# Graph attention in fp32: the small transposes move from the matmul engine to 32x32 turns on VectorE and copies on ScalarE

**Profile.** How to read it: one execution, slowest core, us unless ns; L and a number is a source line. 1 busy time by engine, 2 the same in 40 slices (tenths; PEclk the granted TensorE clock), 3 DMA queues, 4 the chain that set the end, 5 groups by cost and what they waited for, 6 DMA issues and landing times.

```text
span 580.3 us, 9029 instructions
## 1 busy us (share of the span) xinstructions
PE 565.7 (97%) x2831; PEld 478.1 (82%) x2831; DVE 435.4 (75%) x994; ACT 343.5 (59%) x674; POOL 179.8 (31%) x188
## 2 busy tenths in 40 slices
PE   8999999999999999999999999999999999999974
PEld 7888888888888888888888888888888888878853
DVE  4734768787787779777777888778777978867785
ACT  5544456657665656667565665666565565755534
POOL 1121415060431505051331506042241506041253
PEclk9999999999999999999999999999999999999996
DMA  8970707335192735517182634608283632510223
GB/s 291 188 105 1 73 0 73 145 44 128 49 127 90 90 127 64 154 25 121 71 127 90 72 145 49 155 20 137 72 105 112 72 145 38 126 54 1 75 90 127
DMA packets 152246, 54.79 MB, mean 94 GB/s; under 512 B 133796, under 2 KB 133796, under 8 KB 152228
## 3 DMA queue, kind: packets, MB, share of 16 engines
q1 hardware_dynamic: 152064, 54.54, 45.9%
q10 hardware_dynamic: 164, 0.03, 0.0%
HBM read 37.78 MB, written 16.78 MB: 94 GB/s over the span
## 4 chain that ended last, share of the span: by engine, by line
PE 92%; DVE 3%; DMA 2%; ACT 1%; POOL 1%; issue 0%; SPq 0%; POOLq 0%; DVEq 0%
PE ring L1113 66%; PE p_banks L1028 12%; PE o_bank L1028 7%; PE turn_bank L1142 2%; PE turn_bank L1028 2%; PE ring L1050 1%; PE turn_bank L1154 1%; DMA scalars<-in_L_gnn_log_sigma_dram 1%; DMA x_res<-in_L_gnn_W_lang_dram 1%; POOL rstd L368 0%; DVE k_sb L830 0%; PE ring L1269 0%; DVE p_sb L755 0%; DVE x_res L844 0%; ACT p_sb L491 0%
## 5 line engine op out<-in xcount | busy, mean ns | idle before, releaser
L1113 PE MATMUL ring<-xt_hi,tri_lo 128*128 128x512 f32 x320 | 124.6, 389 | 0.0
L1113 PE MATMUL ring<-xt_hi,tri_hi 128*128 128x512 f32 x320 | 124.5, 389 | 0.0
L1113 PE MATMUL ring<-xt_pair,tri_hi 128*128 128x512 f32 x320 | 124.5, 389 | 0.0
L360 POOL TENSOR_TENSOR p_mix<-p_sb,p_far 64x256 f32<-64x256 f32 x64 | 46.9, 732 | 248.8 <-ACT p_far L498 246.3
L670 DVE TENSOR_TENSOR y_both<-ring,y_both 128x512 fp32r<-128x512 f32 x128 | 86.7, 689 | 41.5 <-ACT y_both L432 34.3
L348 POOL TENSOR_TENSOR xt_pair<-xt_raw,xt_hi 128x512 fp32r<-128x512 f32 x64 | 88.4, 1393 | 68.3 <-ACT xt_hi L468 66.2
L1113 PE MATMUL ring<-wvo_hi,xt_hi 128*128 128x512 f32 x256 | 102.7, 401 | 0.0
L1113 PE MATMUL ring<-wvo_hi,xt_pair 128*128 128x512 f32 x256 | 100.3, 392 | 0.0
L1113 PE MATMUL ring<-wvo_lo,xt_hi 128*128 128x512 f32 x256 | 100.2, 391 | 0.0
L432 ACT CAST y_both<-ring 128x512 fp32r<-128x512 f32 x128 | 73.3, 583 | 36.3 <-PE ring L1113 35.9
L432 ACT CAST u_hi<-ring 128x512 fp32r<-128x512 f32 x64 | 37.4, 584 | 82.7 <-PE ring L1113 82.6
(11 more groups left out here) (153 smaller groups left out, 821.6 us busy)
## 6 DMA issues: line engine op xcount, KB each, us to landing
x_in<-in_x_dram SPq DMA_DIRECT2D x64, 256.0 KB, 6.0
x_res<-in_x_dram SPq DMA_DIRECT2D x16, 1024.0 KB, 5.1
out_dram<-x_res SPq DMA_DIRECT2D x64, 256.0 KB, 2.0
x_res<-in_L_gnn_W_lang_dram SPq DMA_DIRECT2D x4, 256.0 KB, 3.9
x_in<-in_L_gnn_W_O_dram SPq DMA_DIRECT2D x4, 256.0 KB, 5.5
x_res<-in_L_gnn_W_grav_dram SPq DMA_DIRECT2D x4, 256.0 KB, 6.2
xt_raw<-in_L_gnn_W_V_dram SPq DMA_DIRECT2D x4, 256.0 KB, 6.7
mask<-in_adj_dram ACTq DMA_DIRECT2D x2, 16.0 KB, 5.5
```

The source lines that it names most:

```text
L360: nc.gpsimd.tensor_tensor(p_mix[rows, pair], p_sb[rows, pair, :, :, h, :], p_far[rows, pair], ALU.add).then_inc(mix_ready, 1)
L1113: done = nc.tensor.matmul(dst[:], lhs_t, rhs, start=m == 0, stop=m == len(terms) - 1)
```

**Starting point.**

| what | value |
|---|---|
| time, median of 3 | 581.86 us (581.64 to 581.9) |
| the profiled execution | 582.06 us, of which the traced span is 580.3 us |
| PE busy | 565.7 us (97%), 2831 matmuls |
| DVE busy | 435.4 us (75%) |
| ACT busy | 343.5 us (59%) |
| POOL busy | 179.8 us (31%) |
| chain that ended last, by engine | PE 92%, DVE 3%, DMA 2%, ACT 1%, POOL 1% |
| of it: PE on turn_bank | L1142 2%, L1028 2%, L1154 1% |

**Computes.**

```python
z_l, z_g, v = h @ W_lang.T, h @ W_grav.T, h @ W_V.T
zn = z_l / maximum(norm(z_l), EPS)
A_l = maximum(zn @ zn.T, 0) * not_eye
d2 = maximum(sq + sq.T - 2 * z_g @ z_g.T, 0)       # sq: row sums of z_g**2
A_g = exp(-d2 / (2 * sigma**2)) * not_eye
K_l, K_g = (A * mask / maximum((A * mask).sum(-1), EPS) for A in (A_l, A_g))
K = w_l * K_l + (1 - w_l) * K_g
out = layernorm(h + (K @ v) @ W_O.T)
```

**Change tried.** P's halves are turned by DVE in 32x32 blocks, which leaves the two off-diagonal blocks of each 64x64 matrix in the wrong partitions; ACT copies those across, four copies of 32 partitions by 128 elements each for a pair of tiles, and as many for the norm rows and for K. The norms are taken from P's diagonal before the transpose, so that the squared norms of the second kind are subtracted once and no row broadcast of them is needed. PE loses its transposes and the row products. The bank that they used becomes a second bank for K u. The order of the work on ACT, DVE and POOL is changed; POOL makes two low parts of x ahead of each addition of P. The wind-down is reordered in the same manner (not shown).

```diff
-        O_BANKS = {A: (o_bank, p_bank[0], p_bank[1], o_bank), B_: (ring[0], p_bank[0], p_bank[1], o_bank)}
+        O_BANKS = {A: (o_bank[0], o_bank[1], p_bank[0], p_bank[1]), B_: (ring[0], ring[1], o_bank[0], o_bank[1])}
 
         def o_bank_of(g, t, winding):
-            return O_BANKS[g][t] if winding and g in O_BANKS else o_bank
+            return O_BANKS[g][t] if winding and g in O_BANKS else o_bank[t % 2]
+
+        def crossings(dst, src):
+
+            for h in range(2):
+                first, second = slice(h * N, h * N + SQ), slice(h * N + SQ, h * N + 2 * SQ)
+                yield dst[first, :, SQ:N], src[second, :, 0:SQ]
+                yield dst[second, :, 0:SQ], src[first, :, SQ:N]
...
+            def cross_p(i, pair):
+
+                act.wait_ge(p_turned_ready, PAIRS * i + pair + 1)
+                once, twice = (p_turned[:, pair, s].rearrange("p (x m) -> p x m", m=N) for s in range(2))
+                for dst, src in crossings(twice, once):
+                    done = nc.scalar.copy(dst, src)
+                done.then_inc(p_crossed, 1)
+
+            def cross_rows(g):
+                act.wait_ge(rows_turned, g + 1)
+                for h in range(2):
+                    first, second = slice(h * N, h * N + SQ), slice(h * N + SQ, h * N + 2 * SQ)
+                    nc.scalar.copy(inv_rows[first, :, SQ:N], inv_rows[second, :, SQ:N])
+                    done = nc.scalar.copy(inv_rows[second, :, 0:SQ], inv_rows[first, :, 0:SQ])
+                done.then_inc(rows_ready, 1)
...
+            def cross_k(g):
+                act.wait_ge(k_turned_ready, g + 1)
+                for dst, src in crossings(k_turned[:, 1], k_turned[:, 0]):
+                    done = nc.scalar.copy(dst, src)
+                done.then_inc(k_crossed, 1)
 
             def kernel_hi(g):
-                act.wait_ge(kt_ready, g + 1)
-                nc.scalar.copy(kt_hi[:].rearrange("p t n -> p (t n)"), turn_bank[:]).then_inc(kt_hi_done, 1)
+                act.wait_ge(k_crossed, g + 1)
+                for h in range(2):
+                    rows = slice(h * N, (h + 1) * N)
+                    done = nc.scalar.copy(kt_hi[rows, :, rows], k_turned[rows, 1])
+                done.then_inc(kt_hi_done, 1)
...
+                if finish:
+                    cross_p(i - 1, 1)
                 pair_up(i, parity, 0)
                 pair_up(i, parity, 1)
+                if finish:
+                    cross_rows(i - 1)
                 take("y", LANG, 3)
                 close_tile(0)
                 take("y", LANG, 0)
                 take("y", GRAV, 0)
+                if finish:
+                    exponential(i - 1)
                 close_tile(1)
                 take("y", GRAV, 3)
                 close_tile(2)
                 take("y", LANG, 2)
-                if finish:
-                    exponential(i - 1)
                 close_tile(3)
                 take("y", GRAV, 2)
                 pair_up(i, parity, 2)
+                if finish:
+                    cross_k(i - 1)
                 take("y", LANG, 1)
                 pair_up(i, parity, 3)
+                if finish:
+                    kernel_hi(i - 1)
                 take("y", GRAV, 1)
                 take("u", 0)
+                transposed_hi(i + 1, 1 - parity, 0)
+                transposed_hi(i + 1, 1 - parity, 1)
                 copy_p(i, 0, finish)
-                if finish:
-                    kernel_hi(i - 1)
+                transposed_hi(i + 1, 1 - parity, 2)
                 move_p(i, 0)
+                transposed_hi(i + 1, 1 - parity, 3)
                 take("u", 1)
-                transposed_hi(i + 1, 1 - parity, 0)
                 if finish:
                     squares(i - 1, 1 - parity, 0)
                 copy_p(i, 1, finish)
-                transposed_hi(i + 1, 1 - parity, 1)
+                if finish:
+                    squares(i - 1, 1 - parity, 1)
                 move_p(i, 1)
-                if finish:
-                    squares(i - 1, 1 - parity, 1)
-                transposed_hi(i + 1, 1 - parity, 2)
+                cross_p(i, 0)
                 take("u", 2)
                 if finish:
                     squares(i - 1, 1 - parity, 2)
-                transposed_hi(i + 1, 1 - parity, 3)
+                    squares(i - 1, 1 - parity, 3)
                 take("u", 3)
...
-            def add_transposed(i, pair):
-
-                dve.wait_ge(pt_ready, PAIRS * i + pair + 1)
+            def turn_p(i, pair):
+
+                after = stage(diag_step, DIAG, PAIRS * i + pair)
+                tiles = slice(2 * pair, 2 * pair + 2)
+                whole = p_mix[:, pair].rearrange("p a k m -> p (a k m)")
                 dve.wait_ge(mix_ready, 2 * (PAIRS * i + pair + 1))
-                turned = turn_bank[:].rearrange("p (a k s n) -> p s a k n", a=2, k=2, s=2)
-                nc.vector.tensor_add(p_mix[:, pair], turned[:, 0], p_mix[:, pair]).then_inc(mix_added, 1)
-                dve.wait_ge(mix_added, PAIRS * i + pair + 1)
+                after(nc.vector.tensor_mul(
+                    diag.rearrange("p (x m) -> p x m", m=N), p_mix[:, pair].rearrange("p a k m -> p (a k) m"),
+                    eye2[:].unsqueeze(1).to_broadcast([P, 4, N])))
+                after(nc.vector.reduce_sum(half_sq[:, :, tiles].rearrange("p k a -> p a k"),
+                                           diag.rearrange("p (a k m) -> p a k m", a=2, k=2), AX_X))
+                if pair:
+                    nc.vector.tensor_scalar(sq_clamped[:], half_sq[:, LANG, :], 2.0, EPS * EPS, ALU.mult,
+                                            ALU.max).then_inc(sq_ready, 1)
+                after(nc.vector.tensor_sub(
+                    p_mix[:, pair, :, GRAV, :], p_mix[:, pair, :, GRAV, :],
+                    half_sq[:, GRAV, tiles].unsqueeze(2).to_broadcast([P, 2, N])))
+                nc.vector.transpose(p_turned[:, pair, 0], whole)
+                nc.vector.transpose(p_turned[:, pair, 1], whole).then_inc(p_turned_ready, 1)
+
+            def add_turned(i, pair):
+
+                dve.wait_ge(p_crossed, PAIRS * i + pair + 1)
                 nc.vector.tensor_add(
-                    s_sb[:, :, 2 * pair:2 * pair + 2, :].rearrange("p k a m -> p a k m"), turned[:, 1],
-                    p_mix[:, pair]).then_inc(s_ready, 1)
-
-            def norms(i):
-
-                after = stage(norms_step, NORMS, i)
-                dve.wait_ge(s_ready, PAIRS * (i + 1))
-                after(nc.vector.tensor_mul(
-                    sdiag[:].rearrange("p k t m -> p (k t) m"), s_sb[:].rearrange("p k t m -> p (k t) m"),
-                    eye2[:].unsqueeze(1).to_broadcast([P, 2 * T, N])))
-                after(nc.vector.reduce_sum(sq[:].rearrange("p k t -> p (k t)"),
-                                           sdiag[:].rearrange("p k t m -> p (k t) m"), AX_X))
-                nc.vector.tensor_scalar_max(sq_clamped[:], sq[:, 0, :], EPS * EPS).then_inc(sq_ready, 1)
+                    s_sb[:, :, 2 * pair:2 * pair + 2, :].rearrange("p k a m -> p a k m"), p_mix[:, pair],
+                    p_turned[:, pair, 1].rearrange("p (a k m) -> p a k m", a=2, k=2)).then_inc(s_ready, 1)
 
             def spread_norms(i):
 
-                after = stage(vec_hi_step, SPREAD, i)
-
-                def on_diagonals(dst, v):
-                    return nc.vector.tensor_mul(
-                        dst[:].rearrange("p k t m -> p (k t) m"), eye2[:].unsqueeze(1).to_broadcast([P, 2 * T, N]),
-                        v[:].rearrange("p k t -> p (k t)").unsqueeze(2).to_broadcast([P, 2 * T, N]))
-
-                after(nc.vector.tensor_copy(vec[:, 1, :], sq[:, 1, :]))
                 dve.wait_ge(inv_norm_ready, i + 1)
-                after(nc.vector.tensor_copy(vec_hi[:], vec[:]))
-                nc.vector.tensor_sub(vec_lo[:], vec[:], vec_hi[:]).then_inc(vec_lo_ready, 1)
-                on_diagonals(dvec_hi, vec)
-                dve.wait_ge(vec_lo_ready, i + 1)
-                on_diagonals(dvec_lo, vec_lo).then_inc(dvec_ready, 1)
-                nc.vector.tensor_scalar(numer[:, 0, :], vec[:, 0, :], w_lang_gate, None, ALU.mult)
+                nc.vector.transpose(inv_rows[:], inv_norm[:].unsqueeze(2).to_broadcast([P, T, N])).then_inc(rows_turned, 1)
+                nc.vector.tensor_scalar(numer[:, 0, :], inv_norm[:], w_lang_gate, None, ALU.mult)
 
             flat = att[:].rearrange("p k t m -> p (k t) m")
 
             def distances(g, after):
+                dve.wait_ge(s_ready, PAIRS * (g + 1))
+                nc.vector.tensor_scalar_min(att[:, 1], s_sb[:, 1], 0.0).then_inc(dist_ready, 1)
                 dve.wait_ge(rows_ready, g + 1)
-                rows = turn_bank[:].rearrange("p (k t m) -> p k t m", k=2, t=T)
-
                 after(nc.vector.scalar_tensor_tensor(
-                    att[:, 1], s_sb[:, 1], -2.0, rows[:, 1], ALU.mult, ALU.add))
-                after(nc.vector.tensor_add(
```

(227 more changed lines are left out.)

127 lines of the change are left out of this document (54 added, 73 removed).

**Outcome.** Change in run time: +9.7%.

The changed kernel takes 638.27 us (median of 4, 637.86 to 639.25) beside 581.75 us for the kernel before (median of 4, 580.84 to 581.9). The ratio is 1.0975 with a 95% interval of 1.0961 to 1.0989: 56.5 us slower.

A forecast was written before the change was run, and what follows sets the result against it. The prediction took a circle of ACT and DVE waits, 35.4 us a step, to bound the kernel. Thirteen steps at 2.4 us more add 31 us, the wind-down may return 5 to 8 us: 606 us, between 575 and 628 us.

The forecast's parts named there:

- The mechanism: In steady steps, ACT and DVE wait for each other in turn, around a circle longer than PE's 31.2 us.
- the length of the circle: In a steady step, about 19.5 us of DVE and 16 us of ACT, 35.4 us against 33.0 us before.
- the wind-down: After the steady steps, the wind-down, free of turn_bank, may give back 5 to 8 us.
- The change takes 1.78 us a step off PE: Three groups of four transposes and one pair of row products leave PE, 1.78 us a step, leaving 31.2 us.
- A crossing copy takes 0.3 us: ACT gets sixteen new copies a step of 32 partitions by 128 elements, 0.3 us each, 4.8 us in all.
- DVE about breaks even: In a step, DVE's 256-element turns, some 0.4 us each, replace the long norm operations at about equal cost.
- The other side: Copies overlap or cost at most 0.2 us, DVE runs ahead, PE keeps 1.78 us a step: about 557 us; faster 0.22.

**Why the prediction was right in its direction and wrong in its size.**

The prediction was 606 us, between 575 and 628 us, slower with a chance of 0.74. The kernel took 638.27 us: slower, but by 56.5 us and not by 24 us.

The main cause is the order of ACT's and DVE's instructions in the changed kernel. The two engines wait for each other around the whole step, 37.0 us, while a step takes 31.09 us where PE bounds it. With the same instructions in another order on these two engines the kernel took 558.03 us. So the operations that replaced PE's transposes do not make it slow by themselves, but only where that order puts them.

The mechanism was right; two terms of the sum failed, the length of the circle and the wind-down. Together they make up the 32 us between 606 and 638 us: the steps cost 52.2 us where 31 us were forecast, and the rest cost 5.0 us where 5 to 8 us were to come back.

- *The change takes 1.78 us a step off PE, which leaves 31.2 us.* Right. In the order in which PE is bound again a step takes 31.09 us.
- *A crossing copy takes 0.3 us, sixteen of them 4.8 us.* Right: 297 ns each, and ACT's work in a step grew from 20.5 to 25.5 us. With twelve of the sixteen left out, a step became 3.7 us shorter, and twelve copies are 3.6 us, so they lie on the path in full.
- *DVE about breaks even.* Right: 25.9 us a step before, 25.7 us after.
- *ACT and DVE answer each other in turn and the circle is longer than PE's work.* Right, and shown from two sides: moving DVE's four turns of the next x out of the way, alone, brought 638.27 down to 611.33 us, and reordering both engines brought it to 558.03 us.
- *The circle takes 35.4 us a step.* This term was too small: 37.04 us. The thirteen steps counted at 2.4 us extra each, 31 us, cost 4.0 us each, 52.2 us. About 0.8 us of the missing 1.6 us is one DVE instruction, the product of P's first pair with the unit matrix that picks out the diagonal: 1.16 to 1.21 us in each of the thirteen steps, where the second pair's takes 0.42 us, and on the chain with its full length. The first runs while POOL subtracts for the low parts of x, and the forecast circle, made of DVE and ACT alone, had no term for POOL. Where the other 0.8 us lie was not separated.
- *The wind-down gives back 5 to 8 us.* This failed. Measured by the exponentials, of which each group has one, the wind-down from the fourteenth on takes 3.4 us more than before, and the part ahead of the first 1.6 us more. That no PE transpose stood in the wind-down any more was a reason for PE alone; but from the fourteenth exponential, at 556.00 us, to 595.51 us the chain has no piece of PE, and DVE and ACT take 36.1 of these 39.5 us of it: they set the first half of the wind-down too, and the prediction did not follow its new order through on them. Most of the loss, 3.1 us, lies between the fourteenth and the fifteenth, 33.48 us where it was 30.38 us. Which of its waits costs that was not tested.

The other side, that the copies overlap or cost 0.2 us or less and PE keeps its 1.78 us a step, for about 557 us, came out as a time (558.03 us) only in that other order, and not by its condition: a copy still cost 297 ns there and not 0.2 us or less.

What stays open: the new order has many moves, and only that of the turns was timed alone. And idle time of ACT did not mean that it had room everywhere: sixteen unused copies put into the kernel before at the changed kernel's places raised a step from 33.0 to 35.7 us, with ACT busy for only 25.2 us of it. Up to 0.7 us of that may be DVE's product with the unit matrix, which took that much longer there beside POOL's work.

**What to carry to other kernels.**

When work moves from the bounding engine to engines with idle time, do not ask only whether their sums fit. Follow each in-order list around the step: every instruction that waits for another engine's latest answer adds that answer's length to the circle, and nothing behind it may pass. Sum the circle (the sum came out 1.6 us short here, and half of that was an instruction that ran beside a third engine); if it is longer than the bounding engine's work, put the asking instruction later, or the answering one earlier where that engine stands idle, before judging the operation itself: here the same instructions took 638 or 558 us.

**What the runs showed of the hardware.**

One instruction on DVE, with both inputs in SBUF, took almost three times its length while POOL worked. From the timeline of the changed kernel:

```profile
315.80 2.54 POOL L347 TENSOR_TENSOR xt_pair<-xt_raw,xt_hi 128x512 fp32r<-128x512 f32 x2 [0.16 <-POOL p_mix L359]
...
317.41 1.21 DVE L786 TENSOR_TENSOR att<-p_mix,eye 128x256 f32<-128x256 f32 x1
...
324.47 0.42 DVE L786 TENSOR_TENSOR att<-p_mix,eye 128x256 f32<-128x256 f32 x1
```

The first ends at 318.62 us, 0.28 us after POOL's pair of subtractions ends (315.80 + 2.54 = 318.34 us); POOL is idle during the second, which takes 0.42 us. It is so in all thirteen steady steps: 1.16 to 1.21 us for the first, 0.42 us for the second. Just ahead of the first, the residual sums of DVE, with one input in PSUM, kept their 0.68 us beside the same POOL work. In the reordered kernel the first one stands clear of these subtractions in every steady step and takes 0.41 us. The kernel before shows the same: its product over 128x512 took 1.05 us beside POOL's subtractions, and one of that shape with both inputs in SBUF, clear of POOL, 0.68 us. The Trainium skill says in "SBUF — State Buffer", section "Who interferes with whom", that a VectorE instruction with two SBUF inputs contends with a GpSimd instruction that reads SBUF, that this contention is an exclusive lock, and that the order of issue decides which of the two blocks. The trace agrees with that: 1.21 us beside POOL, 0.42 us alone. No run here changed POOL's work alone, so this reading rests on the traces.

A copy across partitions on ACT cost the same as a cast of its shape within its partitions: 406 and 403 ns for 64x256. The copy of 32x128 across partitions took 297 ns; there is no other of that shape here to compare it with, but it fits the two casts within their partitions, 403 ns for 256 elements and 622 ns for 512 (a 128x512 cast from SBUF): 0.86 ns an element, an estimate from these two, would give 294 ns.
